# A residual folded into a weight's diagonal, with identity and mask made on GpSimd and the output sent in three parts

## The chip, the cores and the metric

The kernel runs on the 8 cores of one Trainium2 chip. Each core takes 8 of 64 sequences (256 tokens) and shares nothing with the others while it runs. The time is device microseconds of the slowest core. Differences of under about 0.5% can't be told from none in such a measurement.

## What is computed

A token is a row of 512 numbers. Two layers with adapters (LoRA, rank 16, one adapter per sequence) follow each other, each with its residual:

```
x = x + (x @ W0.T + bias + (x @ A[id].T) @ B[id].T)                  # layer 0, 512 -> 512
gate, up = lora(x, W_gate), lora(x, W_up)                            # 512 -> 1376, scale 0.5
x = x + lora(silu(gate) * up, W_down)                                # 1376 -> 512, scale 0.5
```

## The kernel before, in words

Everything is transposed: features lie on the 128 partitions, a core's 256 tokens along the free axis. The input `x_raw` is four tiles of 128 x 256, `w0_raw` four row tiles of 128 x 512. TensorE multiplies in a reduced format, so each operand is split in two parts: ScalarE (ACT) copies the fp32 value into `hi` (rounded), VectorE (DVE) writes `lo = raw - hi`, and TensorE (PE) makes three matmuls (lo*hi, hi*lo, hi*hi) for each product. A matmul has a 128 x 128 weight and 256 columns.

Five engines run programs of their own and meet at semaphores; the order on each engine is the order in which its program is written.

- SP issues loads: `rows` (adapter rows), `w0` tile 0 in two halves, `w0` tiles 1 to 3, `mask` (L187), then 33 pieces of the second layer's weights, which wait for `a0_in` (L191) and, from the third to the sixth, for gathers of `a` (L194). At the end it stores the output in two transfers (`OUT_CUTS`, L196 to L199) of two 128 x 256 tiles each.
- ACT issues the loads of `x` and of `const` (identity and bias, L224 and L225) and then makes the `hi` parts.
- GpSimd (POOL) issues the gathers by adapter id. The first, `a0`, waits for row numbers that DVE computes (L405 to L408, L210); then come `b0`, eight `a`, and two more.
- DVE makes the `lo` parts, masks rank products, adds.
- PE: `w0` tile 0 (L616, L617); four transposes of `a0` against the identity (L618 to L622); `w0` tile 1; eight matmuls of the identity with `x_lo` and `x_hi`, which add the residual x into the four accumulators `out_bank` (L624 to L628); twelve matmuls of rank products (L629 to L636, `rank0_done`); `w0` tiles 2 and 3; from L642 the adapter's second product with `t`, which DVE masks (`t_raw`, L428 to L430), ACT and DVE split (`t_hi`, `t_lo`); then the second layer in 11 blocks, and the last adapter's rows into `out_bank`. The residual of the second layer is `out_bank` itself, which goes on accumulating.

Of the kernel before, what the change touches and what calls it, by code (L numbers as in the profile page):

```python
# [20 lines left out]
ALU = mybir.AluOpType  # L21
# [3 lines left out]
P = 128  # L25
SEQ = 32
H = 512
KT = H // P
R = 16
NSEQ = P // R  # L30
TOK = NSEQ * SEQ
# [4 lines left out]
J = -(-F // P)  # L36
SCALE = 0.5
X_CUTS = ((0, 1), (1, 2), (2, KT))
OUT_CUTS = ((0, 2), (2, KT))
HALVES = (slice(0, H // 2), slice(H // 2, H))  # L40
BGU_FIRST = 4
AW = 2 * KT * R
# [6 lines left out]
def lora_ffn_program(nc, t, outT):  # L49
    ctx = ExitStack()  # L50
    with ctx:
        def sb(name, shape, dt=F32):
            return ctx.enter_context(nc.sbuf_tensor(name, shape, dt))
# [4 lines left out]
        def sem(name):  # L58
            return ctx.enter_context(nc.semaphore(name))
# [6 lines left out]
        w0_raw = sb("w0_raw", [P, KT, H])  # L66
        ffn_raw = sb("ffn_raw", [P, J, 3, H])
        mask_sb = sb("mask_sb", [P, TOK])[:]
        const_sb = sb("const_sb", [P, P + KT])
        ident_raw, bias_sb = const_sb[:, 0:P], const_sb[:, P:]  # L70
        rows_sb = sb("rows_sb", [P, 2, 2 + NSEQ], mybir.dt.int32)
        rank_rows, seq_rows = rows_sb[:, :, 0:2], rows_sb[:, :, 2:]
        a0_raw = sb("a0_raw", [P, H])
# [29 lines left out]
        h_raw = [sb(f"h_raw{i}", [P, TOK]) for i in range(RING)]  # L103
        h_parts = [sb(f"h_parts{i}", [P, 2, TOK], F32R) for i in range(RING)]

        tpart_raw, tpart_hi, tpart_lo = b0_raw[:, 0:TOK], x_hi[:, 0], x_lo[:, 0]
        fold_sb = b0_raw[0:64, TOK:2 * TOK].rearrange("p (q n) -> p q n", q=NQ)
        out_sb = x_raw
# [19 lines left out]
        def out_tile(m):  # L128
            return out_banks[m][:, 0:TOK]
# [4 lines left out]
        def w0_tile(k):  # L134

            return wgu_hi[1 + k // 2][:, k % 2], wgu_lo[1 + k // 2][:, k % 2]
# [3 lines left out]
        x_in = [sem(f"x_in{i}") for i in range(len(X_CUTS))]  # L140
        w0_first_in = [sem(f"w0_first_in{half}") for half in range(2)]
        w0_in = [None] + [sem(f"w0_in{k}") for k in range(1, KT)]
        const_in, mask_in = sem("const_in"), sem("mask_in")
        gate_in, up_in, wd_in = ([sem(f"{n}_in{j}") for j in range(J)] for n in ("gate", "up", "wd"))
        a0_in, b0_in = sem("a0_in"), sem("b0_in")
        a_in = [sem(f"a_in{i}") for i in range(NSEQ)]
# [28 lines left out]
        @block.sync  # L175
        def _(sp):

            def load_w0(k):
                sp.dma_start(w0_raw[:, k, :], t["w0"][k - 1]).then_inc(w0_in[k], 16)

            sp.dma_start(rows_sb[:], t["rows"]).then_inc(rows_in, 16)  # L181
            sp.dma_start(w0_raw[:, 0, HALVES[0]], t["w0_first"][0]).then_inc(w0_first_in[0], 16)  # L182
            sp.dma_start(w0_raw[:, 0, HALVES[1]], t["w0_first"][1]).then_inc(w0_first_in[1], 16)
            load_w0(1)
            load_w0(2)
            load_w0(3)
            sp.dma_start(mask_sb, t["mask"]).then_inc(mask_in, 16)  # L187

            pieces = [(j, s, arrived[j]) for j in range(J) for s, arrived in enumerate((gate_in, up_in, wd_in))]
            pieces.sort(key=lambda piece: piece[0] + 2 * (piece[1] == 2))  # L190
            sp.wait_ge(a0_in, 16)  # L191
            for n, (j, s, arrived) in enumerate(pieces):
                if n in (2, 3, 4, 5):
                    sp.wait_ge(a_in[(2, 4, 6, 7)[n - 2]], 16)  # L194
                sp.dma_start(ffn_raw[:, j, s], t["ffn"][j, s]).then_inc(arrived, 16)
            for tiles in OUT_CUTS:  # L196
                for m in range(*tiles):
                    sp.wait_ge((out_even_ready, out_odd_ready)[m % 2], m // 2 + 1)
                sp.dma_start(outT[:, slice(*tiles), :], out_sb[:, slice(*tiles), :]).then_inc(out_done, 16)  # L199
            sp.wait_ge(out_done, 16 * len(OUT_CUTS))  # L200

        @block.gpsimd
        def _(pool):
            def gather(dst, arrived, table, rows):

                nc.gpsimd.indirect_dma_start(dst, None, table, bass.IndirectOffsetOnAxis(rows.bitcast(U32), 0)  # L206
                                             ).then_inc(arrived, 16)

            ids0, ids1 = rank_rows[:, 0, 0:1], rank_rows[:, 0, 1:2]
            pool.wait_ge(row_ready, 1)  # L210
            gather(a0_raw[:], a0_in, t["a0"], ids0)
            gather(b0_raw[:], b0_in, t["b0"], ids0)
            pool.wait_ge(row_ready, 2)
            for i in range(NSEQ):
                gather(a_raw[:, i], a_in[i], t["a"], seq_rows[:, 0, i:i + 1])
            cut = BGU_FIRST * 2 * P
            gather(b_raw[:, 0:cut], b_in[0], t["b_first"], ids1)
            pool.wait_ge(gate_in[3], 16)
            gather(b_raw[:, cut:], b_in[1], t["b_rest"], ids1)

        @block.scalar
        def _(act):
            for i, cut in enumerate(X_CUTS):
                act.dma_start(x_raw[:, slice(*cut)], t[f"x{i}"]).then_inc(x_in[i], 16)  # L224
            act.dma_start(const_sb[:], t["const"]).then_inc(const_in, 16)  # L225
            act.wait_ge(zeroed, 1)
            nc.scalar.activation(silu_sb[0][:, 0:1], zeros[:], ACT.Silu)

            def w0_split(k):
                act.wait_ge(w0_in[k], 16)  # L230
                nc.scalar.copy(w0_tile(k)[0], w0_raw[:, k, :]).then_inc(w0_hi_ready, 1)

            def wgu_split(j, s):
                act.wait_ge((gate_in, up_in)[s][j], 16)
# [44 lines left out]

            for half, own in enumerate(HALVES):  # L280
                act.wait_ge(w0_first_in[half], 16)
                nc.scalar.copy(w0_tile(0)[0][:, own], w0_raw[:, 0, own]).then_inc(w0_hi_ready, 1)
                x_split(half)
            w0_split(1)
            x_split(2)
            act.wait_ge(const_in, 16)
            nc.scalar.copy(ident[:], ident_raw).then_inc(ident_ready, 1)  # L287
            act.wait_ge(a0T_done, 1)
            nc.scalar.copy(a0T_hi[:].rearrange("p k c -> p (k c)"), a0T_bank[:]).then_inc(a0T_hi_ready, 1)  # L289
# [4 lines left out]
            t_split(1)  # L294
            wgu_split(0, 0)
            wgu_split(0, 1)
            for m in range(KT):
                act.wait_ge(l0_done, m + 1)
                nc.scalar.activation(x1_parts[:, m, 0, :], out_tile(m), ACT.Identity,
                                     bias=bias_sb[:, m:m + 1]).then_inc(x1_hi_ready, 1)  # L300
# [58 lines left out]
        def _(dve):  # L359
# [4 lines left out]
            def w0_rest(k):  # L364
                dve.wait_ge(w0_hi_ready, k + 2)
                hi, lo = w0_tile(k)
                rest(lo, w0_raw[:, k, :], hi).then_inc(w0_lo_ready, 1)
# [43 lines left out]
            def x_rest(i):  # L411
                own = slice(*X_CUTS[i])
                dve.wait_ge(x_hi_ready, i + 1)
                rest(x_lo[:, own], x_raw[:, own], x_hi[:, own]).then_inc(x_lo_ready, 1)

            for half, own in enumerate(HALVES):
                dve.wait_ge(w0_hi_ready, half + 1)
                hi, lo = w0_tile(0)
                rest(lo[:, own], w0_raw[:, 0, own], hi[:, own]).then_inc(w0_lo_ready, 1)
                x_rest(half)  # L420
            w0_rest(1)
            x_rest(2)
            dve.wait_ge(a0T_hi_ready, 1)
            rest(a0T_lo[:].rearrange("p k c -> p (k c)"), a0T_bank[:],
                 a0T_hi[:].rearrange("p k c -> p (k c)")).then_inc(a0T_lo_ready, 1)
            w0_rest(2)
            w0_rest(3)
            dve.wait_ge(rank0_done, 1)  # L428
            dve.wait_ge(mask_in, 16)
            nc.vector.tensor_tensor(t_raw[:], rank_bank[:, 0:TOK], mask_sb, ALU.mult).then_inc(t_raw_ready, 1)  # L430
            dve.wait_ge(bw_hi_ready, 1)
            rest(bw_lo[:], b0_raw[:], bw_hi[:]).then_inc(bw_lo_ready, 1)
# [87 lines left out]
        def _(pe):  # L520
            def mm(out, w, v, start=False, stop=False):
                return nc.tensor.matmul(out, w, v, start=start, stop=stop, skip_group_check=True)  # L522
# [10 lines left out]
            def x_wait(k):  # L533
                pe.wait_ge(x_lo_ready, min(k, 2) + 1)
# [49 lines left out]
            def down_ranks_folded():  # L584

                pe.wait_ge(tpart_lo_ready, 1)
                mm(last_rank_bank[:, 0:TOK], ident[:], tpart_lo)
                mm(last_rank_bank[:, 0:TOK], ident[:], tpart_hi)

# [25 lines left out]

            w0_tiles(0, range(0, 2))  # L616
            w0_tiles(0, range(2, KT))  # L617
            pe.wait_ge(const_in, 16)  # L618
            pe.wait_ge(a0_in, 16)
            for k in range(KT):  # L620
                last = nc.tensor.transpose(a0T_bank[:, cols(k)], a0_raw[:, cols(k)], ident_raw)
            last.then_inc(a0T_done, 1)  # L622
            w0_tiles(1)
            pe.wait_ge(ident_ready, 1)  # L624
            for m in range(KT):
                x_wait(m)
                mm(out_tile(m), ident[:], x_lo[:, m])
                mm(out_tile(m), ident[:], x_hi[:, m])  # L628
            pe.wait_ge(a0T_hi_ready, 1)  # L629
            for k in range(KT):  # L630
                mm(rank_bank[:, 0:TOK], a0T_hi[:, k], x_hi[:, k], start=(k == 0))
                mm(rank_bank[:, 0:TOK], a0T_hi[:, k], x_lo[:, k])
            pe.wait_ge(a0T_lo_ready, 1)
# [129 lines left out]
```

## Time and profile before

| | |
|---|---|
| three runs | 91.48, 91.70, 92.03 us, median 91.7 us |
| the profiled execution | 91.75 us, of which the slowest core's span is 90.2 us |
| spans of the 8 cores | 88.8 to 90.2 us |
| TensorE busy (PE) | 76.1 us, 84% of the span, 600 matmuls |
| VectorE, ScalarE, GpSimd busy | 52.5, 45.0, 12.1 us |
| DMA | 14.55 MB in 7465 packets |

The page's 40 slices, each of 2.25 us:

```profile
PE   0066229996999999999999999999999999999940
DVE  2133324307889189898999988968391603544240
POOL 0087777800000400000000000000000000000000
DMA  0959987979979999999999930000000000000024
```

A digit is the busy share of the slice in tenths. The first five slices and those around the eighth are where PE isn't full; DMA is full until slice 23 and returns at the end for the output. Times below are counted from the start of the core's span; 1.55 us of the execution lie around the span.

### The profile page before, as it was taken

To read this page: it belongs to the slowest core of one execution; us is meant where nothing else is said; L and a number is where in the kernel's file an instruction comes from. 1 tells how busy PE (TensorE), PEld (TensorE's weight loads), DVE (VectorE), ACT (ScalarE), POOL (GpSimd) and SP (SyncE) were. 2 spreads that over 40 slices of the span, in tenths; PEclk is the share of its full clock that TensorE was granted. 3 is DMA by queue.
4 is the path that set the end of the run, shared out by engine and by line. 5 is a ranking of instruction groups with operands and counts; after the bars stand their busy time and mean duration, and the time that the engine had idled before them with its cause. 6 is when DMAs were issued, how large, how long until landed. Compare 5 with 4: busy or idle time off the path is not lost.

```text
span 90.2 us, 1965 instructions; the slowest of 8 cores (88.8 to 90.2 us)
## 1 busy us (share of the span) xinstructions
PE 76.1 (84%) x600; PEld 75.1 (83%) x600; DVE 52.5 (58%) x118; ACT 45.0 (50%) x109; POOL 12.1 (13%) x16
## 2 busy tenths in 40 slices
PE   0066229996999999999999999999999999999940
PEld 0065039985999999999999999999999999999930
DVE  2133324307889189898999988968391603544240
ACT  0623507105696269757879767484571405431140
POOL 0087777800000400000000000000000000000000
PEclk9999999999999999999999999999999999999996
DMA  0959987979979999999999930000000000000024
GB/s 7 194 181 269 346 274 194 297 157 275 268 209 262 277 302 356 310 320 329 311 310 326 316 108 4 0 0 4 7 0 0 0 0 0 7 0 0 0 84 148
DMA packets 7465, 14.55 MB, mean 161 GB/s; under 512 B 1056, under 2 KB 1824, under 8 KB 7328
## 3 DMA queue, kind: packets, MB, share of 16 engines
q1 hardware_dynamic: 6048, 10.37, 39.9%
q0 software_dynamic: 832, 3.47, 12.4%
q10 hardware_dynamic: 576, 0.59, 3.0%
q8 instruction: 5, 0.08, 0.4%
q14 instruction: 4, 0.03, 0.1%
HBM read 13.91 MB, written 0.52 MB: 160 GB/s over the span
## 4 chain that ended last, share of the span: by engine, by line
PE 71%; issue 8%; DMA 6%; another core or an unknown queue 5%; DVE 3%; ACT 2%; SPq 1%; DVEq 0%; ACTq 0%
PE gu_bank L522 45%; PE out_bank L522 22%; DMA w_raw<-w_first_dram 6%; PE rank_bank L522 4%; DVE wgu_lo L362 1%; ACT x_hi L278 1%; DVE bw_lo L362 1%; ACT a0T_hi L289 1%; DVE x_raw L516 1%; DVE a0T_lo L362 1%; DVE t_lo L362 0%; SPq L182 0%; SPq L181 0%; ACT ident L287 0%
## 5 line engine op out<-in xcount | busy, mean ns | idle before, releaser
L522 PE MATMUL gu_bank<-x_parts,wgu_hi 128*128 128x256 f32 x176 | 25.3, 283 | 0.0
L522 PEld LDWEIGHTS gu_bank<-x_parts,wgu_hi 128*128 128x128 f32 x176 | 23.0, 192 | 0.0
L522 PE MATMUL out_bank<-h_parts,wd_hi 128*128 128x256 f32 x88 | 16.3, 283 | 0.0
L362 DVE TENSOR_TENSOR wgu_lo<-ffn_raw,wgu_hi 128x512 fp32r<-128x512 f32 x22 | 15.1, 688 | 0.9
L522 PE MATMUL gu_bank<-x_parts,wgu_lo 128*128 128x256 f32 x88 | 15.1, 283 | 0.0
L522 PEld LDWEIGHTS out_bank<-h_parts,wd_hi 128*128 128x128 f32 x88 | 13.7, 192 | 0.0
L239 ACT CAST wgu_hi<-ffn_raw 128x512 fp32r<-128x512 f32 x22 | 13.3, 614 | 0.0
L522 PEld LDWEIGHTS gu_bank<-x_parts,wgu_lo 128*128 128x128 f32 x88 | 12.6, 192 | 0.0
L522 PE MATMUL out_bank<-h_parts,wd_lo 128*128 128x256 f32 x44 | 12.5, 283 | 0.0
L390 DVE TENSOR_TENSOR h_raw<-gu_bank,silu_sb 128x256 f32<-128x256 f32 x11 | 4.6, 421 | 9.2 <-ACT silu_sb L262 9.2
L206 POOL DMA_INDIRECT a_raw<-a_dram,rows_sb x9 | 9.1, 1009 | 5.8 <-DVE rows_sb L407 3.7
L262 ACT ACTIVATE silu_sb<-gu_bank 128x256 f32<-128x256 f32 x11 | 4.2, 381 | 11.2 <-PE gu_bank L522 11.2
L522 PE MATMUL out_bank<-x_hi,wgu_hi 128*128 128x256 f32 x16 | 4.5, 376 | 6.2 <-ACT x_hi L278 5.4
L522 PEld LDWEIGHTS out_bank<-x_hi,wgu_hi 128*128 128x128 f32 x16 | 3.3, 258 | 6.4 <-issue 6.4
L522 PEld LDWEIGHTS out_bank<-h_parts,wd_lo 128*128 128x128 f32 x44 | 8.4, 192 | 0.0
L362 DVE TENSOR_TENSOR wd_lo<-ffn_raw,wd_hi 128x512 fp32r<-128x512 f32 x11 | 7.5, 686 | 0.5 <-ACT wd_hi L251 0.3
L268 ACT CAST h_parts<-h_raw 128x256 fp32r<-128x256 f32 x11 | 4.5, 406 | 6.0 <-DVE h_raw L390 6.0
L251 ACT CAST wd_hi<-ffn_raw 128x512 fp32r<-128x512 f32 x11 | 6.8, 616 | 0.1
L522 PE MATMUL gu_bank<-tgu_hi,bgu_lo 128*128 128x256 f32 x22 | 6.2, 283 | 0.0
L522 PE MATMUL gu_bank<-tgu_lo,bgu_hi 128*128 128x256 f32 x22 | 6.2, 283 | 0.0
L522 PE MATMUL gu_bank<-tgu_hi,bgu_hi 128*128 128x256 f32 x22 | 6.2, 283 | 0.0
L362 DVE TENSOR_TENSOR wgu_lo<-w_raw,wgu_hi 128x512 fp32r<-128x512 f32 (+1 forms) x5 | 2.8, 582 | 5.3 <-issue 4.0
(86 smaller groups left out, 118.2 us busy)
## 6 DMA issues: line engine op xcount, KB each, us to landing
ffn_raw<-ffn_dram SPq DMA_DIRECT2D x33, 256.0 KB, 11.2
w_raw<-w_dram SPq DMA_DIRECT2D x3, 256.0 KB
out_dram<-x_raw SPq DMA_DIRECT2D x2, 256.0 KB, 2.7
x_raw<-x_dram ACTq DMA_DIRECT2D x2, 128.0 KB, 2.7
w_raw<-w_first_dram SPq DMA_DIRECT2D x2, 128.0 KB, 2.8
x_raw<-x_dram ACTq DMA_DIRECT2D x1, 256.0 KB
a_raw<-a_dram,rows_sb POOLq DMA_INDIRECT x9
mask_sb<-mask_dram SPq DMA_DIRECT2D x1, 128.0 KB
```

What stands on the lines that cost most here:

```text
L206: nc.gpsimd.indirect_dma_start(dst, None, table, bass.IndirectOffsetOnAxis(rows.bitcast(U32), 0)).then_inc(arrived, 16)
L239: nc.scalar.copy(wgu_hi[j % WRING][:, s], ffn_raw[:, j, s]).then_inc(wgu_hi_ready, 1)
L251: nc.scalar.copy(wd_hi[j % RING][:], ffn_raw[:, j, 2]).then_inc(wd_hi_ready, 1)
L262: nc.scalar.activation(silu_sb[j % RING][:], gu_tile(j, 0), ACT.Silu).then_inc(silu_ready, 1)
L268: nc.scalar.copy(h_parts[j % RING][:, 0], h_raw[j % RING][:]).then_inc(h_hi_ready, 1)
L278: nc.scalar.copy(x_hi[:, own], x_raw[:, own]).then_inc(x_hi_ready, 1)
L289: nc.scalar.copy(a0T_hi[:].rearrange("p k c -> p (k c)"), a0T_bank[:]).then_inc(a0T_hi_ready, 1)
L362: return nc.vector.tensor_tensor(lo, raw, f32(hi), ALU.subtract)
L390: nc.vector.tensor_tensor(h_raw[j % RING][:], gu_tile(j, 1), silu_sb[j % RING][:], ALU.mult).then_inc(h_raw_ready, 1)
L516: nc.vector.tensor_scalar(out_sb[:, m, :], out_tile(m), bias_sb[:, m:m + 1], None, ALU.add).then_inc(out_odd_ready, 1)
L522: return nc.tensor.matmul(out, w, v, start=start, stop=stop, skip_group_check=True)
```

## The change

The identity and the mask are no longer loaded. GpSimd fills `mask_sb` with ones, selects from it the identity (128 x 128), then in two selections the block mask (128 x 256, by way of `band_sb`), ahead of its first gather. DVE adds the identity to the diagonal 128 x 128 block of each `w0` tile before ACT and DVE split that tile, and the eight identity matmuls on PE go. The bias is loaded alone (128 x 4). The output leaves in three transfers: two tiles, one tile, one tile.

```
-OUT_CUTS = ((0, 2), (2, KT))
+OUT_CUTS = ((0, 2), (2, 3), (3, KT))
 # SP
-            sp.dma_start(mask_sb, t["mask"]).then_inc(mask_in, 16)
 # GpSimd, ahead of the gathers
+            nc.gpsimd.memset(mask_sb, 1.0).then_inc(ones_ready, 1)
+            pool.wait_ge(ones_ready, 1)
+            nc.gpsimd.affine_select(ident_raw, mask_sb[:, 0:P], [[-1, P]], ALU.is_equal, 0.0, base=0,
+                                    channel_multiplier=1).then_inc(ident_raw_ready, 1)
+            nc.gpsimd.affine_select(band_sb, mask_sb, [[-R, NSEQ], [0, SEQ]], ALU.is_ge, 0.0, base=0,
+                                    channel_multiplier=1).then_inc(band_ready, 1)
+            pool.wait_ge(band_ready, 1)
+            nc.gpsimd.affine_select(mask_sb, band_sb, [[R, NSEQ], [0, SEQ]], ALU.is_ge, 0.0, base=R - 1,
+                                    channel_multiplier=-1).then_inc(mask_ready, 1)
 # ACT
-            act.dma_start(const_sb[:], t["const"]).then_inc(const_in, 16)
+            act.dma_start(bias_sb, t["bias"]).then_inc(bias_in, 16)
             def w0_split(k):
                 act.wait_ge(w0_in[k], 16)
+                act.wait_ge(w0_diag_ready, k + 1)
             for half, own in enumerate(HALVES):
                 act.wait_ge(w0_first_in[half], 16)
+                if half == 0:
+                    act.wait_ge(w0_diag_ready, 1)
 # DVE
+            def w0_diag(k):
+                own = w0_raw[:, k, k * P:(k + 1) * P]
+                nc.vector.tensor_tensor(own, own, ident_raw, ALU.add).then_inc(w0_diag_ready, 1)
+            dve.wait_ge(ident_raw_ready, 1)
+            dve.wait_ge(w0_first_in[0], 16)
+            w0_diag(0)
...
+            dve.wait_ge(w0_in[1], 16)
+            w0_diag(1)
             w0_rest(1)
             x_rest(2)
+            dve.wait_ge(w0_in[2], 16)
+            w0_diag(2)
             dve.wait_ge(a0T_hi_ready, 1)
...
             w0_rest(2)
+            dve.wait_ge(w0_in[3], 16)
+            w0_diag(3)
             w0_rest(3)
             dve.wait_ge(rank0_done, 1)
-            dve.wait_ge(mask_in, 16)
+            dve.wait_ge(mask_ready, 1)
 # PE
             w0_tiles(1)
-            pe.wait_ge(ident_ready, 1)
-            for m in range(KT):
-                x_wait(m)
-                mm(out_tile(m), ident[:], x_lo[:, m])
-                mm(out_tile(m), ident[:], x_hi[:, m])
             pe.wait_ge(a0T_hi_ready, 1)
             for k in range(KT):
+                x_wait(k)
                 mm(rank_bank[:, 0:TOK], a0T_hi[:, k], x_hi[:, k], start=(k == 0))
```

## Rows read from the trace of the kernel before

**Rows 1.** Cores: span in us and mean granted TensorE clock.

```profile
core 1: 90.2 us, clock 0.991
core 5: 89.2 us, clock 1.000
```

**Rows 2.** Chain that ended last, core 4: start us, us, what.

```profile
4.38 8.43 DMA a_raw<-a_dram,rows_sb
...
14.04 4.19 PE out_bank L522 x20
18.23 1.43 PE rank_bank L522 x12
19.66 4.32 PE out_bank L522 x36
```

**Rows 3.** Busy time in one stretch, core 1: engines in the order PE, PEld, DVE, ACT, POOL.

```profile
25.00:86.00 61.00, 61.00 (x511) 61.00 (x510) 42.30 (x96) 35.27 (x90) 0.94 (x1) 1.00 0.46 139
```

**Rows 4.** Timeline, core 1, the identity matmuls: start us, us, engine, line, operation.

```profile
16.30 0.41 PE L522 MATMUL out_bank<-x_lo,ident 128*128 128x256 f32 x1
16.52 0.41 PE L522 MATMUL out_bank<-x_hi,ident 128*128 128x256 f32 x1
...
17.29 0.28 PE L522 MATMUL out_bank<-x_lo,ident 128*128 128x256 f32 x1
17.40 0.28 PE L522 MATMUL out_bank<-x_hi,ident 128*128 128x256 f32 x1
```

**Rows 5.** Timeline, core 1, rank product to adapter: idle before and releaser in brackets.

```profile
18.47 0.64 PE L522 MATMUL rank_bank<-x_hi,a0T_lo 128*128 128x256 f32 x4
...
20.84 0.42 DVE L430 TENSOR_TENSOR t_raw<-rank_bank,mask_sb 128x256 f32<-128x256 f32 x1 [4.22 <-remote]
...
22.43 0.36 PE L522 MATMUL out_bank<-t_hi,bw_lo 128*128 128x256 f32 x1 [0.62 <-DVE t_lo L362]
```

**Rows 6.** Timeline, core 4, the first two of the same.

```profile
19.01 0.64 PE L522 MATMUL rank_bank<-x_hi,a0T_lo 128*128 128x256 f32 x4
...
19.83 0.42 DVE L430 TENSOR_TENSOR t_raw<-rank_bank,mask_sb 128x256 f32<-128x256 f32 x1 [3.12 <-PE rank_bank L522]
```

**Rows 7.** Timeline, core 1, GpSimd and VectorE at the start and at a0T_lo.

```profile
0.57 0.12 POOL L756 MEMSET const-uint8-127<- 128x1 uint8 x1
...
1.13 0.06 DVE L401 MEMSET zeros<- 128x1 f32 x1 [1.13 <-PEq L756]
1.27 0.48 DVE L402 MEMSET tgu_raw<- 128x512 f32 x1
...
3.34 0.24 DVE L407 SCALAR_TENSOR_TENSOR rows_sb<-rows_sb 128x2 int32<-128x2 int32 x2 [1.58 <-DMA rows_sb<-rows_dram]
...
4.37 1.09 POOL L206 DMA_INDIRECT a_raw<-a_dram,rows_sb  x1 [3.68 <-DVE rows_sb L407]
...
14.72 0.69 DVE L362 TENSOR_TENSOR a0T_lo<-gu_bank,a0T_hi 128x512 fp32r<-128x512 f32 x1 [2.99 <-ACT a0T_hi L289]
```

**Rows 8.** Tile a_raw, core 1: ns min/median/max of one, first and last start.

```profile
L362 DVE TENSOR_TENSOR ad_parts<-a_raw,ad_parts x11: 281/284/285, 37.5 to 76.5; 128x128 fp32r<-128x128 f32 x11
```

**Rows 9.** DMA queues, core 1, 9 to 10 us: packets, MB, share of engines.

```profile
q1 hardware_dynamic: 173, 0.24, 71.3%
q0 software_dynamic: 35, 0.14, 38.8%
```

**Rows 10.** Timeline, core 1, the last gather's issue.

```profile
30.54 0.94 POOL L206 DMA_INDIRECT b_raw<-b_rest_dram,rows_sb  x1 [12.49 <-DMA ffn_raw<-ffn_dram]
```

**Rows 11.** DMA queues, core 1, 34 to 35 us: the gathers' queue.

```profile
q0 software_dynamic: 3, 0.03, 13.2%
```

**Rows 12.** Timeline, core 1, output issues on SP's queue.

```profile
86.61 0.34 SPq L199 DMA_DIRECT2D out_dram<-x_raw  x1
...
87.32 0.34 SPq L199 DMA_DIRECT2D out_dram<-x_raw  x1
```

**Rows 13.** DMA queues, core 1, 87.5 to 88 us.

```profile
q1 hardware_dynamic: 92, 0.19, 100.5%
```

More of the change, by code:

```diff
@@ L68, in lora_ffn_program @@
         mask_sb = sb("mask_sb", [P, TOK])[:]
-        const_sb = sb("const_sb", [P, P + KT])
-        ident_raw, bias_sb = const_sb[:, 0:P], const_sb[:, P:]
+        ident_raw = sb("ident_raw", [P, P])[:]
+        bias_sb = sb("bias_sb", [P, KT])[:]
         rows_sb = sb("rows_sb", [P, 2, 2 + NSEQ], mybir.dt.int32)
@@ L104, in lora_ffn_program @@
         h_parts = [sb(f"h_parts{i}", [P, 2, TOK], F32R) for i in range(RING)]
+        band_sb = ranklo_sb[:].rearrange("p q n -> p (q n)")
         tpart_raw, tpart_hi, tpart_lo = b0_raw[:, 0:TOK], x_hi[:, 0], x_lo[:, 0]
@@ L142, in lora_ffn_program @@
         w0_in = [None] + [sem(f"w0_in{k}") for k in range(1, KT)]
-        const_in, mask_in = sem("const_in"), sem("mask_in")
+        bias_in, ident_raw_ready, mask_ready = sem("bias_in"), sem("ident_raw_ready"), sem("mask_ready")
+        ones_ready, band_ready, w0_diag_ready = sem("ones_ready"), sem("band_ready"), sem("w0_diag_ready")
         gate_in, up_in, wd_in = ([sem(f"{n}_in{j}") for j in range(J)] for n in ("gate", "up", "wd"))
@@ L285, in _ @@
             x_split(2)
-            act.wait_ge(const_in, 16)
+            act.wait_ge(ident_raw_ready, 1)
             nc.scalar.copy(ident[:], ident_raw).then_inc(ident_ready, 1)
@@ L296, in _ @@
             wgu_split(0, 1)
+            act.wait_ge(bias_in, 16)
             for m in range(KT):
@@ L586, in down_ranks_folded @@
                 pe.wait_ge(tpart_lo_ready, 1)
+                pe.wait_ge(ident_ready, 1)
                 mm(last_rank_bank[:, 0:TOK], ident[:], tpart_lo)
@@ L617, in _ @@
             w0_tiles(0, range(2, KT))
-            pe.wait_ge(const_in, 16)
+            pe.wait_ge(ident_raw_ready, 1)
             pe.wait_ge(a0_in, 16)
@@ L726 @@
     place = np.arange(P, dtype=np.int32)[:, None]
-    own = np.arange(P)[:, None] // R == np.arange(TOK)[None, :] // SEQ
     shared = {
@@ L731 @@
         "ffn": np.stack([gate, up, down], axis=1),
-        "mask": own.astype(np.float32),
-        "const": np.concatenate([np.eye(P, dtype=np.float32), v["L0_cond_base_bias"].reshape(KT, P).T], axis=1),
+        "bias": v["L0_cond_base_bias"].reshape(KT, P).T,
         "a0": v["L0_cond_lora_A_w"].reshape(-1, H),
```

## Prediction

> **What bounds the kernel now.** I read the cores first: the slowest, core 1, has a span of 90.2 us, the slowest of the other die 89.2 us [rows 1]. Then the chain that ended last, on a core where it has no gap. On core 4 it is one gather followed by TensorE without a pause: the gather of a0 is issued at 4.38 and lands 8.43 us later, at 12.81; the transposes start, and from 14.04 on PE runs out_bank, rank_bank, out_bank back to back [rows 2]. Then one long stretch: from 25 to 86 us PE is busy for 61.00 of 61.00 us [rows 3]. So after a0's landing the kernel is TensorE's list of matmuls, then the output's tail. What shortens PE's list after 12.8 us, or brings a0 earlier, shortens the kernel; what DVE, ACT or POOL do before a0 lands costs nothing as long as a0 and the operands behind it are not later.
>
> One stretch departs from this, and only on cores 0 to 3. On core 4 DVE takes the rank product at 19.83, just behind the last rank matmuls, which start as a group at 19.01 and are shown for 0.64 us [rows 6]. On core 1 the same group starts at 18.47, so it should be taken near 19.3, but DVE starts at 20.84, released by "remote", and PE later waits 0.62 us for t_lo [rows 5]. I don't know what holds it; it is a rival below.
>
> **The sum is made against the profiled execution**, 91.75 us with a span of 90.2 us, 1.55 us around it. The median of the runs is 91.7 us, so the same to 0.1.
>
> **Eight identity matmuls go from PE.** On core 1 the first start 0.22 us apart (16.30, 16.52), the last 0.11 apart (17.29, 17.40) [rows 4]. 256 columns in 0.22 us is TensorE's level of 1.2 GHz, in 0.11 that of 2.4 GHz: the spacing halves during this very group. What are eight matmuls worth that straddle such a step? If the step comes at its time whatever PE is given to do, the twelve rank matmuls behind move into the slow stretch in their place, and what is saved is eight at the fast spacing. I take 0.119 us for that, which is the 1.43 us of twelve rank matmuls on core 4 divided by 12 [rows 2]: 8 x 0.119 = 0.95 us. If the step moved with the work, the saving would be up to 8 x 0.22 = 1.76 us. Below 0.95 nothing speaks for a smaller value as long as PE doesn't wait. I take 0.95, because PE is kept full on both sides of the group and so the step has no reason to come sooner. Bounds: 0.95 to 1.76.
>
> Does PE wait for what now follows directly? The rank matmuls need a0T_lo, which DVE makes at 14.72 for 0.69 us, so it is there at 15.4 [rows 7]; they will be reached at 16.30, where the identity group starts now [rows 4]. There is 0.9 us of cover, and with it gone the wait would begin to cost one for one.
>
> **Four diagonal additions on DVE, 128 x 128.** The nearest row is a two-input 128 x 128 operation at 0.284 us [rows 8], so 4 x 0.284 = 1.14 us of DVE time. Three lie before a0T_lo, where DVE sat idle for 2.99 us waiting for ACT [rows 7]; the work ahead of that wait moves by about 0.35 us per addition with its semaphore and stays inside it, and PE stands waiting for a0 until 12.81 anyhow [rows 2]. The third addition stands ahead of a0T_lo and waits for w0 tile 2; tile 2 is issued 2 us before the gather of a0 and its queue has nearly drained by 10 us [rows 9], so it is there. The fourth stands between the rests of w0 tiles 2 and 3. It makes ACT's split of tile 3 wait for DVE, and behind it queue the adapter's bw_hi on ACT and t_raw on DVE; this puts them about 1 us later, near 17 to 17.5, while the rank product will now end near 17.9. Cost taken: 0. If that cover of half a microsecond were missing, t would be late by the difference, and PE has two more stages of w0 to run before it needs t. Bounds 0 to 0.3.
>
> **Four GpSimd instructions ahead of the gathers.** This is the dearest unknown. POOL's body can begin near 1.1 us, as DVE's does, and its first gather is released by DVE's rows at 3.34 + 0.24 = 3.58, after which it takes until 4.37 [rows 7]. So 2.5 us are free. The trace has no selection. From below: as fast as DVE on the same shapes, that is half of 0.48 for a 128 x 512 fill [rows 7], 0.28 for 128 x 128 [rows 8] and 0.42 twice for 128 x 256 [rows 5], 1.36 us in all. From above: each as long as POOL's gather instruction, 1.09 us [rows 7], with 0.27 us between (its gathers follow each other at such gaps), 4 x 1.36 = 5.4 us. In between: POOL's fill of 128 x 1 takes 0.12, DVE's 0.06 [rows 7], twice; so 2 x 1.36 = 2.7 us, to 3.8, which is 0.2 us too late. I take that, since it is the only row of both engines on one operation. The Trainium skill, GPSIMD Engine Reference, section 3 "Performance versus the Vector engine", also has GpSimd about twice as slow on a two-input addition, 4497 against 2293 ns; a selection has one input, and no row here shows it.
>
> Does a late issue reach a0's landing? The last gather answers: issued at 30.54 [rows 10], its queue moves its first 3 packets only between 34 and 35 [rows 11], about 4 us after issue. The first gather, issued at 4.37, shows 35 packets by 10 us [rows 9]. So that delay belongs to the gather and isn't a queue before it, and what POOL loses is lost one for one. Cost +0.2, bounds 0 to +2.9 (5.4 - 2.5).
>
> **The loads of mask and identity go.** The mask is 128 rows of 1 KB behind w0 on SP's queue, so its packets run near 9 to 11 us, beside a0's. A packet of that queue costs 0.713 x 16 / 173 = 66 ns of one engine [rows 9], 128 of them 128 x 66 / 16 = 0.53 us of all engines. a0 shares the engines with it rather than waiting for all of it. Bounds 0 to -0.53, and I take -0.2. Identity with bias shrinks from 66 KB to 2 KB but keeps its 128 rows; I take 0 for it. The bias is first needed at the end of layer 0, some 20 us after its issue. Together with POOL's +0.2 this cancels.
>
> **The output in three transfers.** Now the issues are at 86.61 and 87.32 [rows 12]. The third tile is ready before the fourth, so its own transfer can go near 87.0, and the fourth tile's near 87.4 instead of 87.32, behind one more issue. The engines are full in between (100.5% from 87.5 to 88, 92 packets, that is 0.5 x 16 x 1.005 / 92 = 87 ns for each 2 KB row) [rows 13]. So the tail is packets: 128 of 87 ns make 0.70 us for the second half now; then it is 256 of 1 KB, at 66 ns [rows 9] 1.06 us, less 0.3 us for starting earlier. Taken: 0. Bounds: -0.35 (packets of half the size at half the time) to +0.7 (the time of a packet unchanged).
>
> **Sum:** 91.75 - 0.95 + 0.2 - 0.2 + 0 = 90.8 us.
>
> **The rivals.** *D, slower: GpSimd is late.* Place: between POOL's start and the first gather. It decides from 2.5 us on for the four instructions, and each microsecond beyond that moves a0, all gathers behind it and SP's weight loads, which wait for a0. At the upper bound the time is 90.8 - 0.2 + 2.9 = 93.5 us; it passes the time of now from 1.2 us late on. For it: no row prices a selection. Against it: the fills at the start are short. The Trainium skill, GPSIMD Engine Reference, section 2.1 "Instruction dispatch", has about 6 us without a visible instruction for the first call of a freshly loaded GpSimd kernel. By that rule the gather would be issued near 10.6, and the estimate would be 97 us; whether a selection counts as such a call no run here shows, and I give it 0.03 of the 0.17.
>
> *C, faster still: the hold on cores 0 to 3 goes.* If the late rank product there has to do with the mask's load or with the order that changes, PE loses its wait of 0.62 us and what stall preceded it [rows 5], cores 0 to 3 come down to the other die: 89.2 - 0.95 + 1.55 = 89.8 us [rows 1]. For it: DVE's wait there is for the rank product and the mask together. Against: the profile names something else.
>
> *B, no change: the hold is fixed in time.* If what released DVE near 20.7 comes at that time whatever PE has done, t_lo is as late as now, PE waits 0.95 us more and the time stays at 91.7 us. For it: "remote" is not PE. Against: on core 4 DVE follows PE by 0.2 us.
>
> *E, the tail:* 1 KB rows cost the whole 0.5 to 0.7 us: 91.4 us.
>
> **How the numbers follow.** A, the forecast, 0.51; C 0.14; B 0.13; D 0.17; E 0.05. A's own range is 90.2 to 91.2. The range takes in C, B, E and the lower part of D: 89.7 to 92.3; left out is about 0.12 of D and a little below. 0.5% is about what a measurement of this kernel can tell from none, so under 91.24 is faster: A, C and a little of E, 0.67. Between 91.24 and 92.16: B, most of E, 0.03 of D, 0.20. Above: 0.13.
>
> **What would show it.** The rank matmuls start right behind w0 tile 1, and the stretch from a0's landing to the end of the rank product is about 0.95 us shorter. POOL's fourth instruction ends before DVE's rows do, or the first gather is later than 4.37 by as much as it doesn't. PE stays full from 25 us to the end. DVE's a0T_lo still waits for ACT and not for w0 tile 2. On cores 0 to 3 the gap between the last rank matmul and t_raw is again near 1.3 us (A), gone (C) or longer (B). The prediction is wrong if the gather of a0 is issued much after 4.4 us, if PE waits for a0T_lo, or if the last transfer ends more than 3.2 us after the last tile is written.

## The result, and the profile after

The changed kernel takes 93.81 us, median of six runs (92.89 to 94.19), against 91.87 us for the kernel before beside it (91.48 to 92.26): ratio 1.0168, 95% interval 1.0112 to 1.0225. The forecast was 90.8 us with a range to 92.3, so it is slower where it should have been faster. Ratios with an interval leave out runs in which one die's clock stood below the other's (four of these six); here that lower clock is part of what is studied, so medians of all runs and counts of cores stand beside them.

The profiled execution took 92.89 us, with a span of 91.3 us on core 3. Its cores, span and mean granted clock, beside [rows 1]:

```profile
core 0: 90.0 us, clock 0.994
core 1: 90.2 us, clock 0.991
core 2: 89.5 us, clock 0.998
core 3: 91.3 us, clock 0.977
core 4: 88.6 us, clock 0.997
core 5: 88.6 us, clock 1.000
```

Core 1 is at 90.2 us as before, core 5 went from 89.2 to 88.6, and core 3, not the slowest before, is now the last, with the lowest clock. The 40 slices of its page, busy share and clock in tenths:

```profile
PE   0043679915999999999999999999999999999960
POOL 5287778820000510000000000000000000000000
PEclk9999999998589999999999999999999999999998
```

Slices 9 to 12 (18 to 27 us) hold the loss. TensorE falls to 1 and 5, and then the clock to 8, 5 and 8. TensorE's timeline on core 3, with VectorE's t_raw, answers to [rows 5]:

```profile
16.36 0.64 PE L551 MATMUL rank_bank<-x_hi,a0T_lo 128*128 128x256 f32 x4
...
18.48 0.28 PE L551 MATMUL out_bank<-x_lo,wgu_hi 128*128 128x256 f32 x1 [0.28 <-issue]
20.66 0.28 PE L551 MATMUL out_bank<-x_lo,wgu_hi 128*128 128x256 f32 x1 [1.90 <-issue]
...
22.64 0.55 PE L551 MATMUL out_bank<-t_hi,bw_lo 128*128 128x256 f32 x1 [0.98 <-DVE t_lo L377]
22.99 0.41 PE L551 MATMUL out_bank<-t_lo,bw_hi 128*128 128x256 f32 x1
...
26.22 0.28 PE L551 MATMUL gu_bank<-x_parts,wgu_lo 128*128 128x256 f32 x1
```

```profile
21.05 0.42 DVE L459 TENSOR_TENSOR t_raw<-rank_bank,mask_sb 128x256 f32<-128x256 f32 x1 [4.27 <-remote]
```

The rank product ends at 17.0, some 2 us sooner than on core 1 before, but VectorE takes it at 21.05, no sooner than the 20.84 of [rows 5]. TensorE idles meanwhile, in 16 to 24 us for 3.16 us against 0.82 on the same core before. Only 0.98 us of this is the wait for t (`t_lo`). The other 2.18 us are pauses ahead of 18.48 and 20.66, among the four matmuls of x_lo by wgu_hi that close w0's tile 2. The program has no wait among these four, and the profile names no releaser ("issue"): on this core TensorE's own list stands still too, until 20.66. The seven matmuls from there on start 0.12 us apart; those from 22.64 on, behind the wait for t, start 0.21 us apart. The granted clock goes with it (columns: PE, PEld, DVE, ACT, POOL busy, clock, DMA share, GB/s):

```profile
20.00:22.00 2.00, 1.00 (x7) 0.88 (x7) 0.95 (x2) 0.44 (x2) 0.00 (x0) 1.00 1.04 291
22.00:24.00 2.00, 1.36 (x6) 1.39 (x7) 1.79 (x4) 1.29 (x3) 0.00 (x0) 0.57 0.71 217
24.00:26.00 2.00, 2.00 (x13) 2.00 (x12) 0.90 (x2) 0.66 (x2) 0.00 (x0) 0.58 0.95 216
26.00:28.00 2.00, 2.00 (x19) 2.00 (x18) 0.97 (x4) 1.88 (x5) 0.00 (x0) 1.00 1.09 311
```

In single microseconds it is 0.50 from 23 to 25, the level of 1.2 GHz. The 18 matmuls from t_lo to the first gate product take 22.64 to 26.22, 3.58 us; on core 1, where the clock stayed at 1.00, they take 22.40 to 24.62, 2.22 us. One such stretch costs 1.36 us here. The Trainium skill, TensorE: Matmul & The Clock Gate, section "HAM oscillation — how this bites in real kernels", has the same pattern: TensorE waits for a transfer, its clock falls, and the next tile begins at the low level. The trace agrees on the fall and on the slow start behind it; what stands ahead of them here is no transfer that the profile names, but the pauses of 0.28, 1.90 and 0.98 us.

GpSimd at the start, core 3, beside [rows 7]:

```profile
1.06 0.31 POOL L210 MEMSET mask_sb<- 128x256 f32 x1 [0.36 <-POOLq L780]
1.51 0.29 POOL L212 TENSOR_SCALAR_AFFINE_SELECT ident_raw<-mask_sb 128x128 f32<-128x128 f32 x1
1.76 0.44 POOL L214 TENSOR_SCALAR_AFFINE_SELECT ranklo_sb<-mask_sb 128x256 f32<-128x256 f32 x1
2.32 0.44 POOL L217 TENSOR_SCALAR_AFFINE_SELECT mask_sb<-ranklo_sb 128x256 f32<-128x256 f32 x1
4.48 1.25 POOL L207 DMA_INDIRECT a_raw<-a_dram,rows_sb  x1 [1.71 <-DVE rows_sb L422]
```

All four are done at 2.76, and the gather still waits for VectorE's rows. On cores 4 to 7, where t comes early, TensorE now overtakes its supply, which it never did from 25 us on before. Core 4's waits, and, from the chain that ended last on this core, what lies behind the third of them:

```profile
28.64 1.19 PE L551 MATMUL gu_bank<-x_parts,wgu_hi 128*128 128x256 f32 x8 [1.14 <-ACT wgu_hi L251]
31.88 0.71 PE L551 MATMUL gu_bank<-x_parts,wgu_lo 128*128 128x256 f32 x4 [0.61 <-DVE wgu_lo L377]
46.32 0.47 PE L551 MATMUL rank_bank<-h_parts,ad_parts 128*128 128x256 f32 x2 [0.74 <-DVE h_parts L377]
```

```profile
16.90 4.92 DMA a_raw<-a_dram,rows_sb
...
24.79 5.37 DMA ffn_raw<-ffn_dram
...
30.92 11.65 DMA b_raw<-b_rest_dram,rows_sb
```

Here t_raw comes at 15.69, 4.1 us sooner than in [rows 6], and 2.5 us of that are given back in these three waits. The chain goes back from the last gather through a load of the weights to a gather of a.

### The profile page after: what moved, and what is told of

It is laid out like the page before. It is cut to its first block, busy times and chain, and to the rows that moved or that the text cites. A ratio compares the mean times of both kernels' runs of the same rounds, so it can differ in the third digit from the quotient of the medians.

```text
span 91.3 us, 1969 instructions; the slowest of 8 cores (86.7 to 91.3 us)
## 1 busy us (share of the span) xinstructions
PE 76.5 (84%) x592; PEld 75.4 (83%) x592; DVE 53.4 (58%) x122; ACT 45.3 (50%) x109; POOL 14.9 (16%) x20
## 4 chain that ended last, share of the span: by engine, by line
PE 72%; issue 8%; DVE 7%; another core or an unknown queue 4%; DMA 3%; ACT 0%; SPq 0%; DVEq 0%; ACTq 0%
PE gu_bank L551 44%; PE out_bank L551 23%; PE rank_bank L551 4%; DMA w_raw<-w_first_dram 3%; DVE wgu_lo L377 3%; DVE x_lo L377 1%; DVE w_raw L434 1%; DVE bw_lo L377 1%; DVE x_raw L545 1%; DVE a0T_lo L377 1%; DVE t_lo L377 0%; ACT wgu_hi L296 0%; SPq L183 0%; DVE t_raw L459 0%
## 5 line engine op out<-in xcount | busy, mean ns | idle before, releaser
L207 POOL DMA_INDIRECT a_raw<-a_dram,rows_sb x9 | 9.7, 1082 | 3.9 <-issue 2.2
L551 PE MATMUL out_bank<-x_lo,wgu_hi 128*128 128x256 f32 x16 | 4.6, 365 | 2.2 <-issue 2.2
```

## The experiments

Theory T: TensorE's idle ahead of t grows because t is held on one die whatever TensorE has done; after the longer idle the clock falls, and that costs more than the change saves. Rivals: the earlier a0 alone (L), the third output transfer (O), a clock that falls for another reason (K). "Idle" is counted over 16 to 24 us, pauses in TensorE's list and the wait for t together. In e9 to e14, run on another chip, the held cores are 4 to 7, in unchanged order too (e10: t_raw at 21.0 to 21.3 there, 18.7 to 19.8 on cores 0 to 3). In the tables "held" means that die.

**e1: the eight matmuls back.**

```
 w0_tiles(1)
+pe.wait_ge(ident_ready, 1)
+for m in range(KT):
+    x_wait(m)
+    mm(gu_bank[1][:, 0:TOK], ident[:], x_lo[:, m], start=True)
+    mm(gu_bank[1][:, 0:TOK], ident[:], x_hi[:, m], start=True, stop=True)
 pe.wait_ge(a0T_hi_ready, 1)
```

> The changed kernel with eight identity matmuls put back where they stood, into a bank that nothing reads; all else as changed. Theory T (the idle of TensorE ahead of t has become long enough for the granted clock to fall to 0.50 on cores of die 0, which costs 1.4 to 1.7 us): the eight fill 0.95 us of that idle, the stretch at 0.50 goes on most cores, out_bank's 18 matmuls take 2.4 instead of 3.7 us on the slowest core, and the time is 91.5 to 92.6 us. Rival L (the earlier landing of a0 alone does the harm, however much work stands behind it): 93.5 to 94.2. Rival O (the third output transfer does it): 93.8 to 94.8, the eight on top.

Measured 92.77 us (before 91.65; ratio 1.0099, 1.0048 to 1.015): eight matmuls more, a lower time than the changed kernel's 93.81. It lies just above T's 91.5 to 92.6. t_raw stays at 20.4 to 20.9 on cores 0 to 3, and one core still falls to 0.50, after 2.07 us of idle, all of it pauses in TensorE's list. L's 93.5 to 94.2 falls. Half of the loss is left, so the matmuls are one part. In the profiled run the last core is core 6, of the other die, at 91.0 us and clock 1.00, with 2.95 us of idle in 24 to 84 us: not all of what is left is the clock.

**e3: the output in two transfers.**

```
-OUT_CUTS = ((0, 2), (2, 3), (3, KT))
+OUT_CUTS = ((0, 2), (2, KT))
```

> The changed kernel with the output in two transfers, as before. Theory T: 93.4 to 94.2 us, since the harm is done by 26 us; the last transfer's end lies 0 to 0.4 us later behind the last tile. Rival O (the third transfer costs the 1.9 us): 91.5 to 92.2.

Measured 93.23 us (92.8 to 93.97): the loss stays, so O falls, though the value is 0.2 under T's range. Three of cores 0 to 3 fell to 0.50 here, after idles of 5.29, 3.22 and 4.42 us; the fourth, with 2.42, did not.

**e4: eight matmuls ahead of the wait for t.**

```
+for m in range(KT):
+    mm(gu_bank[1][:, 0:TOK], a0T_hi[:, m], x_lo[:, m], start=True)
+    mm(gu_bank[1][:, 0:TOK], a0T_hi[:, m], x_hi[:, m], start=True, stop=True)
 pe.wait_ge(bw_lo_ready, 1)
 pe.wait_ge(t_lo_ready, 1)
```

> The changed kernel with eight matmuls more on TensorE (a0T_hi by x's parts, into a bank that nothing reads) directly ahead of its wait for t. Theory T: on cores 1 to 3, where TensorE waits there, they run inside the wait and the granted clock stays at 1.00 from 20 to 26 us: 91.8 to 92.8 us on the slowest core; on cores 4 to 7, where t comes early, they cost up to 0.95 us, which leaves them under the cores of die 0. Rival K (the clock falls for another reason than the idle): the stretch at 0.50 stays, 93.5 to 94.8.

Measured 92.68 us (91.93 to 93.58, four runs). The time is T's; the clock is not quite: cores 1 and 2 still fall, after idles of 3.00 and 3.61 us. On core 1 the eight fill the whole wait for t, and the pauses that are left stand ahead of them, in w0's tile 2 (the longer one, and the first matmul with t):

```profile
20.38 0.41 PE L551 MATMUL out_bank<-x_lo,wgu_hi 128*128 128x256 f32 x2 [2.62 <-issue]
...
23.52 0.41 PE L551 MATMUL out_bank<-t_hi,bw_lo 128*128 128x256 f32 x1
```

So the clock also falls without a wait for t, and work put at that wait does not reach the pauses. What T says on its cost holds, that eight idle matmuls are enough to end it does not.

**e5: the loads of mask and const back**, into tiles that nothing computes with (`h_raw`, not yet in use; e2, the same with tiles of its own, has no time, as it doesn't fit into SBUF).

```
 load_w0(3)
+sp.dma_start(idle_mask, t["mask"]).then_inc(idle_in[0], 16)
...
 act.dma_start(bias_sb, t["bias"]).then_inc(bias_in, 16)
+act.dma_start(idle_const, t["const"]).then_inc(idle_in[1], 16)
...
+dve.wait_ge(idle_in[0], 16)
+dve.wait_ge(idle_in[1], 16)
 dve.wait_ge(rank0_done, 1)
```

> The changed kernel with the loads of mask and const put back where they stood, into tiles that nothing computes with. a0 should land 1 to 2 us later again (transposes from 12.5 to 13.9 us on the cores instead of 10.9 to 12.1). Theory T: t_raw stays at 20.1 to 21.2 us on most cores of die 0, so TensorE's idle in 16 to 24 us shrinks from the changed kernel's 1.4 to 3.2 us to 1 to 2.2 us, the stretch at 0.50 becomes rarer, and the time is 91.5 to 92.8 us. Rival L (the earlier landing does the harm whatever the idle): as the kernel before less the eight matmuls, 90.8 to 91.3. Rival O (third output transfer): 93.5 to 94.2.

Measured 92.69 us (ratio 1.0092, 1.0055 to 1.013), as T has it. The transposes start at 12.3 to 13.4 us instead of 10.9 to 12.1: these two loads held a0 by 1.2 us on the mean of the eight cores (0.3 to 2.4). t_raw stays at 20.3 to 21.3 on cores 0 to 3. The later a0 brings half back, as e1's eight matmuls did.

**e6: marks on VectorE.** Each mark is a fill of 128 x 1. `probe` is 1 when the first rank matmul is done and 2 when the eighth is.

```
 w0_rest(3)
+nc.vector.memset(mark0[:], 0.0)
+dve.wait_ge(probe, 1)
+nc.vector.memset(mark1[:], 0.0)
+dve.wait_ge(probe, 2)
+nc.vector.memset(mark2[:], 0.0)
 dve.wait_ge(rank0_done, 1)
+nc.vector.memset(mark3[:], 0.0)
```

> The changed kernel with four marks on VectorE (memsets of 128x1): mark0 behind w0's last low part, with no wait for TensorE; mark1 behind the first rank product's semaphore, mark2 behind the eighth's, mark3 behind the last's, then t_raw. Three theories of the hold on cores 0 to 3, all with t_raw at 20.1 to 21.2 us there. P (TensorE holds back: its products are dispatched and don't end): mark0 at 16 to 17 us, mark1 or mark2 late at about 20. S (the last semaphore is late to arrive): mark0 to mark2 by 18 us, mark3 and t_raw at 20 to 21. V (VectorE doesn't get its instructions): mark0 or another mark with its wait long over stands 3 us or more behind the instruction ahead of it. On cores 4 to 7 each mark follows its semaphore within 0.3 us by every theory.

Core 3, VectorE, then TensorE's first and last rank matmuls:

```profile
18.26 0.06 DVE L459 MEMSET mark<- 128x1 f32 x1
20.69 0.06 DVE L461 MEMSET mark<- 128x1 f32 x1 [2.37 <-remote]
20.79 0.06 DVE L463 MEMSET mark<- 128x1 f32 x1
20.89 0.06 DVE L465 MEMSET mark<- 128x1 f32 x1
20.96 0.42 DVE L467 TENSOR_TENSOR t_raw<-rank_bank,mask_sb 128x256 f32<-128x256 f32 x1
```

```profile
15.46 0.55 PE L559 MATMUL rank_bank<-x_hi,a0T_hi 128*128 128x256 f32 x1 [0.85 <-issue]
...
17.31 1.05 PE L559 MATMUL rank_bank<-x_hi,a0T_lo 128*128 128x256 f32 x4
```

The first rank matmul starts at 15.46; VectorE passes its semaphore at 20.69, and the eighth's and the last's within 0.20 us more. Eleven matmuls at 0.119 us [rows 2] take 1.31 us, so TensorE wasn't at work on them in those 0.20 us: on this core they were done, and what reports them came late and together. On core 1 it is the same (20.79 to 20.99); on core 0 mark2 and mark3 come at 18.42 and 19.85, 1.5 and 2.4 us behind the end that TensorE's rows show; core 2 trails by 1 to 2 us and takes t at 18.21; cores 4 to 7 follow within 0.3. None of the three theories has all of it. Cores 1 and 3 look like P (mark1 is late), core 0 is nearer S (mark1 is in time, the later ones are not). VectorE's own instructions (V) are an unlikely cause: mark0 stands right behind the instruction ahead of it (core 3: 17.62 for 0.69 us, then 18.26), and on core 1 ScalarE too takes the transposes' signal 3.7 us late. Nor does any packet of an instruction queue move on cores 1 and 3 from 12 to 22 us, so nothing shows an engine that lacks its instructions.

**e7: TensorE kept at work from 2 us on.** `warm(n)` issues n transposes of the identity into a bank that nothing reads.

```
+pe.wait_ge(ident_raw_ready, 1)
+warm(18)
 w0_tiles(0, range(0, 2))
+warm(8)
 w0_tiles(0, range(2, KT))
+warm(8)
```

> The changed kernel with 34 transposes of the identity into a bank that nothing reads: 18 ahead of w0's first tile, 8 between its halves, 8 ahead of a0's transposes, all where TensorE waits for loads. TensorE comes to full clock earlier than 13 to 18 us, so it reaches the rank product 0.5 to 1.5 us sooner. Theory T: where t_raw stays at 20.1 to 21.2 us on die 0, the idle ahead of t grows past 3 us on most of these cores, the stretch at 0.50 comes on them, and the time is 93.5 to 95 us. Rival W (the end of the hold moves with TensorE's own start): t_raw moves to 17 to 19.5 us on all cores and the time is 89.8 to 91.3 us.

Measured 96.46 us (96.34 to 97.35), and W fell the hard way: TensorE works earlier and the kernel is 4.8 us slower than before. The loss is over T's range, because on cores 0, 1 and 3 the hold catches an earlier signal, that of the transposes. ScalarE takes it at 20.1 to 20.9 us, the rank product begins only then, and t_raw follows its end by 0.23 us, at 24.0 to 24.8. ScalarE, VectorE, TensorE and the clock on core 1:

```profile
20.93 0.59 ACT L303 CAST a0T_hi<-gu_bank 128x512 fp32r<-128x512 f32 x1 [9.37 <-remote]
```

```profile
24.84 0.42 DVE L459 TENSOR_TENSOR t_raw<-rank_bank,mask_sb 128x256 f32<-128x256 f32 x1 [0.23 <-PE rank_bank L551]
```

```profile
11.87 0.63 PE L658 MATMUL gu_bank<-ident_raw,a_raw 128*128 128x128 f32 x4 [0.83 <-issue]
...
21.77 0.55 PE L551 MATMUL rank_bank<-x_hi,a0T_hi 128*128 128x256 f32 x1 [7.85 <-ACT a0T_hi L303]
```

```profile
18.00:20.00 2.00, 0.00 (x0) 0.00 (x0) 0.00 (x0) 0.00 (x0) 0.00 (x0) 0.65 0.79 191
20.00:22.00 2.00, 0.23 (x1) 0.26 (x2) 0.38 (x1) 1.07 (x2) 0.00 (x0) 0.50 0.69 216
```

The transposes start at 11.87; ScalarE sees them done at 20.93, released by "remote". So the end of the hold lies near 20 to 21 us here too. TensorE idles for 7.85 us, and the clock falls in them.

**e8: three output transfers alone**, in the kernel before.

```
-OUT_CUTS = ((0, 2), (2, KT))
+OUT_CUTS = ((0, 2), (2, 3), (3, KT))
```

> The kernel before with its output in three transfers and nothing else. Theory T: the last transfer ends 0.1 to 0.4 us sooner behind the last tile, 91.3 to 91.9 us, same. Rival O (the third transfer costs): 92.5 to 93.7 us.

Measured 91.73 us, ratio 1.0003 (0.9966 to 1.004): nothing.

**e9: both back**, the edits of e1 and e5 together.

> The changed kernel with both put back: the eight identity matmuls (into a bank that nothing reads) and the loads of mask and const (into tiles that nothing computes with). GpSimd's four instructions, the four diagonal adds and the three output transfers stay. Theory T: TensorE's idle in 16 to 24 us on die 0 is back at 0.5 to 1.3 us, the stretch at 0.50 is as rare as before, and the time is 91.4 to 92.1 us. If GpSimd's work, the adds or the transfers cost something by themselves: 92.4 to 93 us, with the same idle.

Measured 91.89 us, ratio 1.004 (0.9999 to 1.0081). The two halves add up: with both back the loss is gone but for 0 to 0.8%, which is all that is left for GpSimd's work, the adds and the output together.

**e10 and e11: work that is needed, moved into the idle**, in the kernel before and in the changed one.

```
 w0_rows(KT - 1, 1)
+w0_rows(KT - 1, 2)
+w0_rows(KT - 1, 3).then_inc(w0_used, 1)
 pe.wait_ge(bw_lo_ready, 1)
 pe.wait_ge(t_lo_ready, 1)
 b_rows(0, l0_done)
-w0_rows(KT - 1, 2)
 b_rows(1, l0_done)
-w0_rows(KT - 1, 3).then_inc(w0_used, 1)
 b_rows(2, l0_done)
```

> The kernel before with the six products of w0's tile 3 for the third and fourth column block moved ahead of TensorE's wait for t (0.71 us of work that the sum needs anyway). Theory T: on die 0 they fill the idle of 0.74 to 1.0 us ahead of t, out_bank closes up to 0.7 us sooner, and the time is 90.9 to 91.5 us. Rival X (the rows of x1 then come at ScalarE's and VectorE's pace of 0.72 us a tile, and TensorE waits for them): 91.5 to 91.9 us. Where the hold is short (cores 4 to 7) up to 0.7 us of delay to the first tile of x1, which those cores have to spare.

> The changed kernel with the same six products moved ahead of the wait for t. Theory T: TensorE's idle in 16 to 24 us shrinks by 0.7 us on die 0 and six products fewer stand behind t: the stretch at 0.50 becomes rarer and the time is 91.9 to 93.2 us. Rival K (the clock falls for another reason than the idle): the stretch at 0.50 stays as frequent, 93.2 to 93.8 us.

e10: 91.66 us, ratio 1.0015 (0.9987 to 1.0043). No gain, against T; its time is X's. The held cores still idle 0.45 to 1.38 us in 16 to 24 us. At most 0.21 us of this is the wait for t (up to 0.74 in the unchanged order); the rest are pauses in TensorE's list, which the move doesn't touch. And all eight cores now wait 0.25 us for the first rows of x1, as X has it. e11: median 92.83, within T's range, from 91.05 to 93.58; its ratio to the kernel before is 1.0007 (0.9971 to 1.0042). Held cores that keep their clock end at 88.91 us on the mean (before, same chip: 89.62), so the move does gain 0.7 us there, and 15 of 40 fall and lose it.

**The count over all timed runs.** A core's mean clock under 0.985 marks such a fall in most cases (some in the kernel before leave the span as it is: 89.0 us at 0.976):

| kernel | us, median | held cores under 0.985 | mean span above it, us | under it, us |
|---|---|---|---|---|
| before (with e1) | 91.65 | 9 of 52 | 89.57 | 90.81 |
| before (with e5) | 91.69 | 4 of 76 | 89.69 | 90.47 |
| after | 93.81 | 15 of 24 | 89.64 | 91.47 |
| e3, output in two | 93.23 | 14 of 20 | 90.17 | 91.24 |
| e1, matmuls back | 92.77 | 16 of 40 | 89.68 | 91.39 |
| e5, loads back | 92.69 | 13 of 40 | 89.82 | 91.02 |
| e4, wait filled | 92.68 | 6 of 16 | 89.78 | 91.10 |
| e6, marks | 92.72 | 2 of 8 | 89.67 | 91.60 |
| e9, both back | 91.89 | 5 of 40 | 89.98 | 90.40 |
| e7, earlier still | 96.46 | 23 of 24 | 89.30 (one) | 93.16 |
| e8, output alone | 91.73 | 2 of 40 | 89.82 | 92.05 |
| e10, before, six earlier | 91.66 | 4 of 40 | 89.64 | 91.62 |
| e11, after, six earlier | 92.83 | 15 of 40 | 88.91 | 90.47 |

A held core that keeps its clock takes 89.6 us before and after: eight matmuls less and an earlier a0 are worth nothing there. One that loses it takes 91.47, 1.8 us more, and of four cores the slowest counts: in none of the six runs of the changed kernel did all four keep it. On the other die it is 1 of 24 cores of the changed kernel and 7 of 128 of the kernel before. It isn't the chip: e3, the changed kernel but for its output, has 14 of 20 on the chip on which the kernel before has 9 of 52. This speaks against K: the count follows the idle, through two different fillers and both ways.

**e12 to e14: what holds t?** One of two groups of transfers is held until t_raw; one run each.

```
 e12  pool.wait_ge(t_raw_ready, 1)      ahead of the gathers of a
 e13  if n == 2: sp.wait_ge(t_raw_ready, 1)      ahead of the ffn loads
 e14  as e12, and without SP's waits for a_in
```

> The changed kernel with GpSimd waiting for t_raw ahead of the eight gathers of a (and so most loads of the ffn weights, which wait for those, later too). It tells of the hold alone; the whole is 95 to 110 us, since the weights come late. If the transfers of 8 to 21 us hold TensorE's results back on cores 0 to 3: t_raw at 15.5 to 18.5 us on all eight cores. If not: t_raw at 20.1 to 21.2 us on three or four of cores 0 to 3 as in the other runs.

> The changed kernel with the loads of the ffn weights from the third on held until t_raw, the gathers as they are. It tells of the hold alone; the time is 95 to 110 us, since the weights come late. If the traffic of the loads holds TensorE's results back: t_raw at 16 to 18 us on all eight cores. If the gathers do: t_raw at 20 us or later on three or four cores of one die.

> The changed kernel with the eight gathers of a held until t_raw, and the loads of the ffn weights free of their waits for those gathers, so that they go from a0's landing on. If the gathers hold TensorE's results back: t_raw at 16 to 18 us on all eight cores. If the traffic of the loads does: t_raw at 20 us or later on three or four cores of one die. The time is 91 to 97 us, since a comes late.

In e12 t_raw comes at 16.2 to 17.7 us on all eight cores (101.24 us in all), in e14 at 15.3 to 18.9 (104.09, more than the 91 to 97 expected). In e13 it is at 16.0 to 17.4 on cores 0 to 3, but at 18.1, 21.3, 20.4 and 21.2 on cores 4 to 7 (99.26). Core 5 in e13, then in e14, the last rank matmuls and t_raw:

```profile
16.68 0.64 PE L553 MATMUL rank_bank<-x_hi,a0T_lo 128*128 128x256 f32 x4
21.25 0.42 DVE L461 TENSOR_TENSOR t_raw<-rank_bank,mask_sb 128x256 f32<-128x256 f32 x1 [4.78 <-remote]
```

```profile
16.25 0.76 PE L550 MATMUL rank_bank<-x_hi,a0T_lo 128*128 128x256 f32 x4
17.19 0.42 DVE L458 TENSOR_TENSOR t_raw<-rank_bank,mask_sb 128x256 f32<-128x256 f32 x1 [1.23 <-PE rank_bank L550]
```

The hold goes with GpSimd's gathers of a, not with the loads of the weights.

**e15 and e16: some gathers behind t.** The gathers from the fifth (e15) or the seventh (e16) on wait for t_raw, SP's loads for the earlier ones alone.

```
 for i in range(NSEQ):
+    if i == 4:      # e16: 6
+        pool.wait_ge(t_raw_ready, 1)
     gather(a_raw[:, i], ...)
```

> The changed kernel with the first four gathers of a where they are and the last four (and b_first's behind them) held until t_raw; the loads of the ffn weights wait for the first four alone. If the gathers behind 14 us hold t_raw: it comes at 16 to 18.5 us on all cores; the last row of a then lands 5 to 6 us behind its issue at about 21 us, 1 to 2 us late for agu, and the time is 90.5 to 93.5 us. If the first four are enough for the hold: t_raw at 20 us or later on cores of one die, and 95 us or more.

> The same with six gathers where they are and the last two (and b_first's) held until t_raw. If the hold needs the last gathers: t_raw at 16 to 18.5 us on all cores and 90 to 92 us. If the earlier ones do: t_raw at 20 us or later on cores of one die, the rows later by 3 to 4 us there, and 94 to 96 us.

On the hold both are as the first case has it: t_raw at 16.0 to 18.1 us on all cores in e15; at 16.8 to 17.2 in e16 but for core 1 (19.23, its a0T_hi held until 15.32). The times are not: 99.96 us (ratio 1.0804, 1.0674 to 1.0934) and 96.82 us (1.0541, 1.0451 to 1.0631). TensorE waits 6.7 to 8.5 and 3.5 to 6.1 us behind 24 us, and all eight cores spend several microseconds between 26 and 41 us at 0.50. The wait is for a's parts (`agu`), behind the late gathers, which are issued 4 to 7 us later than in the changed kernel in e15 and 1 to 6 us in e16. So their delay costs more than the hold. And as e16 leaves the first six gathers in place, the hold needs the later ones on all cores but one.

## Why the prediction was wrong

**The step that failed** is the place of the hold. The forecast saw that on core 1 VectorE takes the rank product 1.5 us late and that "remote" releases it [rows 5], and still let the end of the hold move with TensorE's list (case A, 0.51). It doesn't: e1, e3 and e5 move the rank product and leave t_raw at 20.1 to 21.3 us on held cores, as [rows 5] have it. By the forecast's own sign, the gap between the end of the rank matmuls and t_raw, it is case B: 2.9 to 4.1 us on cores 1 to 3 instead of 1.3. Rival B had this ("fixed in time", 0.13) and priced it at no change.

**The term that was missing** is the clock. B's price took TensorE's longer wait as lost time and no more. The longer idle, at the wait and in the list ahead of it, also takes the clock down: 1.36 us for 18 matmuls on core 3, 1.8 us on the mean of the cores that fell. With it a saving on the way into a hold with a fixed end becomes a loss.

**Eight matmuls, -0.95.** The rank matmuls do start right behind w0's tile 1, and the list is shorter; the saving went into the idle. On the other die it went into waits for weights: "PE full from 25 us to the end" no longer holds there (core 4, 2.5 us), and cores that keep their clock take 88.1 us on the mean (88.5 in the kernel before, beside e1 and e5). So even where nothing is held the shorter list and the earlier a0 give only about 0.4 us. The forecast also took the spacing of 0.22 us ahead of its step for the 1.2 GHz level; the granted clock of that stretch stands at 1.00 (core 1 before, 16 to 17 us), so what sets that spacing isn't shown.

**The loads of mask and identity, -0.2 (bounds 0 to -0.53).** The term was mis-sized: the transposes start 0.7 to 2.0 us sooner on the eight cores (core 1: 11.57 against 12.85), and putting the loads back undoes it (e5). Pricing them as a share of the engines' time missed how long a0 stood behind them. The larger gain went into the idle, and so into the loss.

**GpSimd, +0.2 (bounds 0 to +2.9).** The size was too high and near nothing: 0.29 us for 128 x 128 and 0.44 for 128 x 256, against VectorE's 0.28 and 0.42, not twice. D falls, and so does the rule of the Trainium skill, GPSIMD Engine Reference, section 2.1 "Instruction dispatch", as applied here: the four end at 2.76 us, with no such pause. The first gather is issued at 4.48, 0.8 us behind VectorE's rows, as in [rows 7].

**Four additions, 0, and the output, 0.** The additions take 0.28 to 0.29 us, and a0T_lo waits for nothing of them. The output alone is 1.0003 (e8), so E falls too. Together with GpSimd's work they cannot be worth over 0.8% (e9).

**C**, that the hold goes, happened for the most part on core 0 (t_raw at 17.40 in the profile), without gain for the kernel, since cores 1 to 3 keep it; core 0 itself takes 90.0 us as against 89.9.

What stays open: how the gathers delay TensorE's signals to ScalarE and VectorE and stop its list, why on one die only, why it ends near 20 to 21 us, and why single cores escape it (core 0 in the changed kernel's profile and in e4, core 2 in e6). The link between idle and clock is by count, and the lengths overlap: in the profiled runs of before, after and e1 to e11 the nine longest idles of held cores in 16 to 24 us (3.00 to 5.77 us) all ended at 0.50; of the 39 others four did (2.07 to 2.76 us), while eight more between 2.08 and 2.74 us kept 1.00. At a second place, the waits for a's parts in e15 and e16 (3.3 to 8.5 us), all 16 cores of the two profiled runs fell to 0.50.

## What to carry to other kernels

Before counting a saving, look for the next wait on its way and ask what ends that: if it ends by something else, the saving only lengthens the idle, and TensorE may pay for the idle a second time with its clock (1.8 us on the cores that fell here). So price a longer TensorE wait from a stretch at the low clock, not as nothing. A wait whose releaser the profile can't name is not a detail: find out what it moves with before building on either side of it.

## What had not been expected of the hardware

- Gathers issued by GpSimd in 7 to 19 us go with late signals from TensorE on one die: over 8 us (e7, core 1: transposes at 11.87 for 0.63, taken at 20.93), and none on any core with the gathers of a behind t (e12, e14).
- TensorE itself pauses there among matmuls with no wait between them: 1.90 us on core 3 of the changed kernel, 2.62 us on core 1 of e4.
- More TensorE work at the start made the kernel slower: 34 idle transposes, 96.46 us against 93.81.
- GpSimd's selections run at the pace of VectorE's two-input operations on these shapes (0.29 and 0.44 us against 0.28 and 0.42).
